# Graph attention edges: 18 of every 64 table gathers done by one-hot products on TensorE

### What does this kernel compute?

```python
h = (x_flat @ W_gat).reshape(M, HEADS, NUM_EXPERTS)          # M = 16384, 4 heads x 4
a_src = (h * att_src).sum(-1)
a_dst = (h * att_dst).sum(-1)
e = leaky_relu(a_src[src] + a_dst[dst], 0.2)
ee = exp(e - segment_max(e, dst)[dst])
alpha = ee / (segment_sum(ee, dst)[dst] + 1e-16)
agg = segment_sum(h[src] * alpha[:, :, None], dst)
```

### What was edited?

Gathers now fetch only the first 46 columns of a chunk. The other 18 come from the copy of the table in SBUF, in three groups of six. Row n of the table lies on partition n >> 7, tile n & 127. VectorE writes for each edge a one-hot row of 512 values (bf16) over n >> 5, ordered as four blocks (tiles of 32) of 128 partitions. TensorE transposes the four blocks, ScalarE copies them out of PSUM, and TensorE multiplies each with 512 columns (32 tiles of 16 values) of the table, which has been split beforehand into three bf16 parts that add up to the float32 value exactly: 4 blocks x 3 parts accumulate in one PSUM bank. ScalarE copies the bank to SBUF. VectorE multiplies by a mask that keeps one of the 32 tiles, sums over them, and recomputes the four `a_src` values from the fetched `h`. A group's selection is followed by the one-hot rows of the same group of the next chunk; both stand between two chunks of the softmax. ScalarE's exponential is now placed among its copies.

```diff
     return v.scalar_tensor_tensor(out, x, 0.2, x, ALU.mult, ALU.max)
 
 
-def edge_softmax(nc, g, q):
+def edge_softmax(nc, g, q, att_src):
 
     C = 64
     NI = ROW // (2 * C)
+    GROUPS, PER_GROUP = 3, 6
+    ON_PE = GROUPS * PER_GROUP
+    BY_DMA = C - ON_PE
+    PARTS, BLOCKS, BANKS = 3, 4, 4
+    LOW = TILES // BLOCKS
+    WIDE = LOW * CH
     with Stage(nc, "edges") as st:
         flat = g.X[:].rearrange("p t d -> p (t d)")
         rows = flat[:, 0:2 * C * TAB].rearrange("p (k c r) -> p k c r", k=2, r=TAB)
...
         last_dst = st.sb("last_dst", [P, HEADS2])
         state = g.GT[:].bitcast(F32)[:, 0:2 * C * ST].rearrange("p (k c r) -> p k c r", k=2, r=ST)
         soft = RunningSoftmax(st, P, C)
+        hot = g.GT[:, 4 * C * ST:4 * C * ST + ON_PE * BLOCKS * P].rearrange("p (t v) -> p t v", v=BLOCKS * P)
...
+        att = st.sb("att", [P, CH])
+        prod = st.sb("prod", [P, PER_GROUP, CH])
...
+        turn_p = [st.ps(f"turn_p{m}", [P, BLOCKS * P], BF16) for m in range(2)]
+        banks = [st.ps(f"bank{m}", [P, WIDE]) for m in range(BANKS)]
...
+                sp.dma_start(att[:], att_src.rearrange("h e -> (h e)").partition_broadcast(P)).then_inc(att_in, 16)
                 sp.sem_inc(stored[0], 16)
                 sp.sem_inc(stored[1], 16)
                 with sp.Fori(0, NI) as i:
...
 
             @block.gpsimd
             def _(pool):
+                nc.gpsimd.iota(nodes_i[:], pattern=[[1, BLOCKS], [BLOCKS, P]], base=-BLOCKS * P // 2,
+                               channel_multiplier=0).then_inc(numbered, 1)
+                nc.gpsimd.iota(lows_i[:], pattern=[[1, LOW]], base=0, channel_multiplier=0).then_inc(numbered, 1)
                 with pool.Fori(0, NI) as i:
                     for k in range(2):
                         pool.wait_ge(idx_ready, 2 * i + k + 1)
                         wait_apart(pool, rows_used, 2 * i + k + 1, passed)
-                        for c in range(C):
+                        for c in range(BY_DMA):
                             nc.gpsimd.indirect_dma_start(
                                 out=rows[:, k, c, :], out_offset=None, in_=q.t_table,
                                 in_offset=bass.IndirectOffsetOnAxis(ap=idx[:, k, c:c + 1], axis=0)).then_inc(gathered[k], 16)
 
+            @block.tensor
+            def _(pe):
+                def turn(n, t):
+                    if t % PER_GROUP == 0:
+                        pe.wait_ge(hot_ready, n * GROUPS + t // PER_GROUP + 1)
+                    for b in range(BLOCKS):
+                        m = nc.tensor.transpose(turn_p[t % 2][:, b * P:(b + 1) * P], hot[:, t, b * P:(b + 1) * P], g.identb[:])
+                    m.then_inc(turned, 1)
+
+                def fetch(n, t, k):
+                    wait_apart(pe, copied, n * ON_PE + t + 1, pe_passed)
+                    pe.wait_ge(fetched_in, n * ON_PE + t + 1)
+                    for b in range(BLOCKS):
+                        for p in range(PARTS):
+                            m = nc.tensor.matmul(banks[(k * ON_PE + t) % BANKS][:], hotT[:, t % 2, b * P:(b + 1) * P],
+                                                 parts[p][:, b * LOW:(b + 1) * LOW, :].rearrange("p t c -> p (t c)"),
+                                                 start=b == 0 and p == 0, stop=b == BLOCKS - 1 and p == PARTS - 1)
+                    m.then_inc(bank_full, 1)
+
+                def two(n, last):
+                    for k in range(2):
+                        for t in range(ON_PE):
+                            if t < ON_PE - 1:
+                                turn(n + k, t + 1)
+                            elif not last or k == 0:
+                                turn(n + k + 1, 0)
+                            fetch(n + k, t, k)
+
+                pe.wait_ge(split, 2 * PARTS - 1)
+                turn(0, 0)
+                with pe.Fori(0, NI - 1) as i:
+                    two(2 * i, False)
+                two(2 * NI - 2, True)
+
             @block.scalar
             def _(act):
-                with act.Fori(0, NI) as i:
+                act.sem_inc(fetched_in, BANKS)
+
+                def turned_out(n, t):
+                    act.wait_ge(turned, n * ON_PE + t + 1)
+                    nc.scalar.copy(hotT[:, t % 2, :], turn_p[t % 2][:]).then_inc(copied, 1)
+
+                def take(n, t, k):
+                    group = n * GROUPS + t // PER_GROUP
+                    if t % PER_GROUP == 0:
+                        wait_apart(act, selected, group + 1, act_passed)
+                    act.wait_ge(bank_full, n * ON_PE + t + 1)
+                    nc.scalar.copy(fetched[:, (k * GROUPS + t // PER_GROUP) % 2, t % PER_GROUP].rearrange("p u c -> p (u c)"),
+                                   banks[(k * ON_PE + t) % BANKS][:]).then_inc(fetched_in, 1)
+
+                def exps(n):
+                    act.wait_ge(diff_ready, n + 1)
+                    nc.scalar.activation(soft.diff[:], soft.diff[:], ACT.Exp).then_inc(exped, 1)
+
+                def two(n, first):
                     for k in range(2):
-                        act.wait_ge(diff_ready, 2 * i + k + 1)
-                        nc.scalar.activation(soft.diff[:], soft.diff[:], ACT.Exp).then_inc(exped, 1)
+                        for t in range(ON_PE):
+                            turned_out(n + k, t)
+                            if t > 0:
+                                take(n + k, t - 1, k)
+                            elif k > 0 or not first:
+                                take(n + k - 1, ON_PE - 1, 1 - k)
+                            if t == 2 and (k > 0 or not first):
+                                exps(n + k - 1)
+
+                two(0, True)
+                with act.Fori(1, NI) as i:
+                    two(2 * i, False)
+                take(2 * NI - 1, ON_PE - 1, 1)
+                exps(2 * NI - 1)
 
             @block.vector
             def _(v):
...
                     fetch(k, k).then_inc(idx_ready, 1)
                 v.wait_ge(own, BEFORE)
 
+                def prepare(n, j):
+                    group = n * GROUPS + j
+                    src = q.src_row.bitcast(I32)[:, ds(n * C + BY_DMA + j * PER_GROUP, PER_GROUP)]
+                    tiles = slice(j * PER_GROUP, (j + 1) * PER_GROUP)
+                    vec.tensor_scalar(place_i[:, 0, :], src, 5, None, ALU.logical_shift_right).then_inc(placed, 1)
+                    vec.tensor_scalar(place_i[:, 1, :], src, LOW - 1, None, ALU.bitwise_and).then_inc(placed, 1)
+                    v.wait_ge(placed, 4 * group + 2)
+                    vec.tensor_copy(place[:], place_i[:]).then_inc(placed, 1)
+                    v.wait_ge(placed, 4 * group + 3)
+                    vec.tensor_scalar(place[:, 0, :], place[:, 0, :], -BLOCKS * P / 2, None, ALU.add).then_inc(placed, 1)
+                    v.wait_ge(placed, 4 * group + 4)
+                    vec.tensor_tensor(mask[:, tiles, :], bc(lows[:], 1, PER_GROUP), bc(place[:, 1, :], 2, LOW),
+                                      ALU.is_equal).then_inc(hot_masked, 1)
+                    for t in range(PER_GROUP):
+                        m = vec.tensor_scalar(hot[:, j * PER_GROUP + t, :], nodes[:], place[:, 0, t:t + 1], None, ALU.is_equal)
+                    m.then_inc(hot_ready, 1)
+                    v.wait_ge(hot_ready, group + 1)
+
+                def select(n, j, k):
+                    group = n * GROUPS + j
+                    at = fetched[:, (k * GROUPS + j) % 2]
+                    to = rows[:, k, BY_DMA + j * PER_GROUP:BY_DMA + (j + 1) * PER_GROUP, :]
+                    v.wait_ge(fetched_in, n * ON_PE + (j + 1) * PER_GROUP + BANKS)
+                    v.wait_ge(hot_masked, group + 1)
+                    vec.tensor_tensor(at, at, bc(mask[:, j * PER_GROUP:(j + 1) * PER_GROUP, :], 3, CH), ALU.mult).then_inc(weighed, 1)
+                    v.wait_ge(weighed, 3 * group + 1)
+                    vec.reduce_sum(to[:, :, 0:CH], at.rearrange("p t u c -> p t c u"), AX.X).then_inc(selected, 1)
+                    v.wait_ge(selected, group + 3)
+                    vec.tensor_tensor(prod[:], to[:, :, 0:CH], bc(att[:], 1, PER_GROUP), ALU.mult).then_inc(weighed, 1)
+                    v.wait_ge(weighed, 3 * group + 2)
+                    vec.reduce_sum(to[:, :, CH:TAB], prod[:].rearrange("p t (h e) -> p t h e", h=HEADS2), AX.X).then_inc(weighed, 1)
+                    v.wait_ge(weighed, 3 * group + 3)
+
                 def chunk(c, k, i, ahead):
                     turn = 2 * i + k
                     link = chain(v, own, turn, PER, BEFORE)
...
                                                    ALU.mult, ALU.add)
                     m.then_inc(starts_used, 1)
                     v.wait_ge(starts_used, turn + 3)
-                    v.wait_ge(gathered[k], 16 * C * i + 16 * C)
+                    v.wait_ge(gathered[k], 16 * BY_DMA * i + 16 * BY_DMA)
                     if ahead:
                         fetch(c + 2, k).then_inc(idx_ready, 1)
```

(50 more changed lines are left out.)

### What did one profiled run look like?

How to read it: one execution, slowest core, us unless ns; L and a number is a source line. 1 busy time by engine, 2 the same in 40 slices (tenths; PEclk the granted TensorE clock), 3 DMA queues, 4 the chain that set the end, 5 groups by cost and what they waited for, 6 DMA issues and landing times. The chain is left out here.

```text
span 8371.5 us, 89833 instructions
## 1 busy us (share of the span) xinstructions
PE 3934.8 (47%) x34493; PEld 2151.6 (26%) x34493; DVE 4223.4 (50%) x7529; ACT 1988.1 (24%) x3044; POOL 2858.0 (34%) x2786
## 2 busy tenths in 40 slices
PE   4839699594458999400000000000000057949998
PEld 2622366321235666300000000000000014833332
DVE  7869788688337888401111111111111246657776
ACT  3514334342235666100000000000000023213332
POOL 0000100000682000177777777777777511000000
PEclk7859899797679999655555555555555578969999
DMA  0000000011200000001001001001001000000000
GB/s 13 2 5 6 28 8 18 23 51 33 32 18 6 2 2 2 35 6 21 16 16 21 16 16 20 16 16 21 16 16 20 11 4 2 3 13 1 1 1 21
DMA packets 147549, 120.72 MB, mean 14 GB/s; under 512 B 81394, under 2 KB 131732, under 8 KB 145364
## 3 DMA queue, kind: packets, MB, share of 16 engines
q1 hardware_dynamic: 65102, 85.65, 3.4%
q0 software_dynamic: 82048, 29.29, 3.4%
q10 hardware_dynamic: 12, 0.39, 0.0%
HBM read 42.67 MB, written 37.86 MB: 10 GB/s over the span
## 5 line engine op out<-in xcount | busy, mean ns | idle before, releaser
L2476 POOL DMA_INDIRECT X<-gat_node_table,edges_idx x2048 | 2166.0, 1058 | 675.6 <-issue 670.4
L572 PE MATMUL gates_gt<-identb,GT 128*128 128x128 bf16 x64 | 6.9, 287 | 3285.6 <-DVE GT L563 3284.6
L572 PEld LDWEIGHTS gates_gt<-identb,GT 128*128 128x128 bf16 x64 | 5.6, 132 | 3286.9 <-DVE GT L563 3284.7
L2500 DVE COPY edges_idx<-X 128x64 int32 (+1 forms) x32 | 6.8, 216 | 1457.3 <-DMA X<-gat_node_table,edges_idx 1457.2
L2485 ACT ACTIVATE edges_diff<-edges_diff 128x512 f32<-128x512 f32 x32 | 20.1, 629 | 2802.5 <-issue 2802.5
L1204 ACT ACTIVATE GT<-attc_sc,attc_nm 128x256 f32<-128x256 f32 x1024 | 399.5, 480 | 78.7 <-issue 48.4
L794 DVE TENSOR_TENSOR expd_act_out<-expd_act_out,expd_h 128x1024 f32<-128x1024 f32 x256 | 312.6, 1221 | 201.6 <-ACT expd_act_out L762 201.6
L2426 DVE TENSOR_TENSOR_SCAN GT<-edges_decay,GT,edges_addend 128x64 f32<-128x64 f32 x640 | 213.1, 377 | 397.0 <-issue 325.9
L1269 DVE TENSOR_REDUCE attc_mx<-attc_sc 128x4 f32<-128x1024 f32 x256 | 313.3, 1224 | 183.2 <-PE attc_sc L1127 101.6
L762 ACT ACTIVATE expd_act_out<-expd_hp 128x1024 f32<-128x1024 f32 x256 | 261.9, 1023 | 526.0 <-PE expd_hp L684 526.0
L1218 ACT ACTIVATE GT<-attc_sct 128x1024 f32<-128x1024 f32 x256 | 262.0, 1024 | 494.6 <-PE attc_sct L1138 312.3
(11 more groups left out here) (713 smaller groups left out, 9173.2 us busy)
## 6 DMA issues: line engine op xcount, KB each, us to landing
X<-gat_node_table,edges_idx POOLq DMA_INDIRECT x2048
gat_states<-GT SPq DMA_DIRECT2D x32, 768.0 KB
XT<-XT SPq DMA_DIRECT2D x32, 256.0 KB
XT<-XT SPq DMA_DIRECT2D x64, 128.0 KB
XT<-XT SPq DMA_DIRECT2D x128, 64.0 KB
gat_starts<-nodes_zeros SPq DMA_DIRECT2D x4, 1088.0 KB
attb_q<-attb_rows SPq DMA_DIRECT2D x256, 2.0 KB
XT<-XT SPq DMA_DIRECT2D x128, 32.0 KB
```

The costliest lines, as they stand in the source:

```text
L2476: nc.gpsimd.indirect_dma_start(out=rows[:, k, c, :], out_offset=None, in_=q.t_table, in_offset=bass.IndirectOffsetOnAxis(ap=idx[:, k, c:c ...
```

### How fast was the old version?

| | before |
|---|---|
| median of 3 runs | 8373.32 us (8368.0 to 8374.67) |
| profiled execution, its own time | 8373.28 us |
| its span in the trace | 8371.5 us |
| busy over the span: TensorE, VectorE, ScalarE, GpSimd | 3934.8, 4223.4, 1988.1, 2858.0 us |
| edge stage: first gather, last scan | 3679.8 us, 6540.2 us |
| TensorE busy and granted clock from 3660 to 6400 us | 0.0 us, 0.50 |
| GpSimd busy, 4200 to 6400 us | 1680.19 of 2200 us |
| VectorE busy, 4200 to 6400 us | 335.89 of 2200 us |

### What was predicted before the run?

GpSimd's gathers were taken to bound the edge stage at 88.8 us a chunk. A period of 70 us saves 19 x 32 = 600 us, less some 30 us at the start: 8373 - 570 gives about 7800 us, range 7640 to 8060.

### Did it help?

The kernel now needs 7.6% more time.

The changed kernel takes 9004.44 us (median of 8 runs, 9001.03 to 9019.69) against 8373.18 us; the ratio is 1.0758, 95% interval 1.0746 to 1.0769. It is 631 us slower where 570 us less was forecast. The profiled execution took 9003.83 us, its span 9002.1 us.

The account below looks back on a forecast made before the run.

Parts of the forecast that it names:

- GpSimd for the limit before: Edge stage before the change: GpSimd's 64 gathers at 1.39 us each take 88.8 us, the period of a chunk.
- the removal of 18 of 64: GpSimd's gathers in the edge stage: 46 left take 63.8 us a chunk, 25 us less, at most 800 us over 32 chunks.
- The sizes of what was added: New work per chunk on other engines: VectorE 32 us beside its 29 us, 61 us together; TensorE 66 us.
- TensorE was put at 66 us a chunk: TensorE in the edge stage: 18 x 12 products of 512 columns, 58 us, and 72 transposes, about 8 us.
- The sum over 32 table tiles: VectorE's selection: each pass over 3072 elements was priced at 3.6 us, from a reduction of 1024 in 1.21 us.
- selections and one-hot rows: VectorE's added work per chunk: six passes 22 us, 18 one-hot rows 4.5 us, some 25 small operations 6 us; 32 us.
- the softmax: VectorE's existing work per chunk, copy and scans included: about 29 us, of which about a dozen are issue gaps between scans.
- The start, put at 30 us: Start of the stage: splitting the table and filling the new pipeline cost some 30 us.
- three engines stand near 64 us: Edge stage after the change, per chunk: GpSimd 63.8 us, VectorE 61 us, TensorE 66 us.
- 70 us together: Period of a chunk after the change: above each of three engines coupled by double buffers, taken as 70 us, saving 600 us.
- a milder rival: VectorE's issue gaps of 1.0 us spread to the new instructions, its chunk 75 to 90 us; slower overall had chance 0.13.
- The rival it named first: TensorE stays at 0.50 clock in the edge stage: chunk about 100 us, kernel about 8750 us; slower overall had chance 0.13.

### Why was the prediction wrong?

**The main cause** is a delay that the forecast did not have. While GpSimd issues indirect gathers one after the other, instructions that TensorE has finished are held up, about 1.4 us for each once the gathers have run for some 20 us (the late phase), and ScalarE gets TensorE's signals that much later. A tile has 32 instructions of TensorE, so in that late phase it takes 44.1 us instead of 2.81. In the loop the tiles of the second group fell into that time: VectorE waited 48 us for them, finished its chunk late, and so freed the row buffer late, for which GpSimd then stood idle some 46 us. A chunk took 106.7 us instead of 89.7, and the kernel 9004.44 us instead of 8373.18. With one gather a chunk instead of 46 and all else in place a chunk took 63.9 us and the kernel 7582.82 us; with as many rows (fixed ones, without the lookup) loaded by SyncE, 7586.98 us.

**What was right.** The forecast took GpSimd for the limit before, at 1.39 us a gather, and the removal of 18 of 64 for worth at most 800 us. With 46 gathers and nothing in their place the kernel took 7574.90 us, 812 us less than the kernel before beside it (798 less than its median).

**The sizes of what was added** were off, but not decisively. TensorE was put at 66 us a chunk and needs 18 x 2.81 = 51 us where nothing holds it up. The sum over 32 table tiles takes VectorE 5.32 us instead of 3.6 (it reads with a stride of 16 values; no run varied it), so selections and one-hot rows take some 36 us a chunk instead of 32; the softmax takes 13 us instead of 29, since its twenty sum scans now follow each other without gaps (5.32 us; they run at the end of GpSimd's idle time and in the first microseconds of the next gathers). The start, put at 30 us, is the term that was furthest off: the first sum scan came 92 us later than before, since the first tiles too came 44 us apart; with one gather a chunk it came no later than before (3769.6 us in both). There the whole came to 63.9 us a chunk, under the 70 forecast.

**The step that failed** is the one from "three engines stand near 64 us" to "70 us together". It took TensorE's prices from stages without gathers and supposed that engines with separate work meet only in buffers. The kernel before had shown that they do not: VectorE's scans, which wait for nothing, started 1.40 us apart beside the gathers (start us, us, operation [idle before]):

```profile
4823.85 2.46 DVE L2426 TENSOR_TENSOR_SCAN GT<-edges_decay,GT,edges_addend 128x64 f32<-128x64 f32 x9 [2.08 <-remote]
...
4837.81 0.38 DVE L2426 TENSOR_TENSOR_SCAN GT<-edges_decay,GT,edges_addend 128x64 f32<-128x64 f32 x1 [1.02 <-issue]
4839.22 0.38 DVE L2426 TENSOR_TENSOR_SCAN GT<-edges_decay,GT,edges_addend 128x64 f32<-128x64 f32 x1 [1.02 <-issue]
```

The forecast saw these gaps, but kept them on VectorE and priced them at 75 to 90 us as a milder rival; the same 1.40 us falls on each of TensorE's 576 instructions of a chunk that is finished in the late phase. That these scans and TensorE's signals are held up by the same thing is inferred from the equal step.

**The rival it named first**, a TensorE held at half clock, is not the cause, though its 8750 us lie near: the granted clock was 0.88 over a stretch of 24 us that TensorE worked through, and 0.61 over 40 us in which it had 5.83 us of work. With one gather a chunk it was 0.90 from 4200 to 5400 us, against 0.76 in the changed kernel. And at the half clock the twelve products of a tile took 5.3 us (4988.96 to 4994.24) instead of 2.75, which is 2.5 of the 44 us. Nor is the order of ScalarE's work: with ScalarE's exponential placed ten tiles later a chunk still took 97.9 us, and the wait had only moved.

**The shared port.** In the Trainium skill's page "SBUF — State Buffer" (section "Who interferes with whom") the only contention between engines at that memory is the port pair that VectorE and GpSimd share, and TensorE and ScalarE never wait on anyone. Here TensorE's finished work is held up by GpSimd's gathers, 44.1 us a tile against 2.81. TensorE has no part in that port pair, so the rule would give no delay here, and the measurement decides; what it is that the two engines share, no run shows.

### What carries over to other kernels?

Before work is moved to another engine beside a stream of GpSimd gathers, look for gaps between instructions that wait for nothing in that stage, and price the new work by its number of instructions as well as by its busy time. If engines must work beside it, fewer instructions cost less (8077.99 us with a third of the products, against 9004.44), and loads from SyncE's queue, where the addresses allow it, cost far less (7586.98 us, with fixed rows). Where a trace puts a wait down to a transfer that was over long ago, compare the time at which the producer finished with that at which the consumer started: the signal itself may be late.

### What did the runs show of the hardware?

- Beside GpSimd's indirect gathers each instruction that TensorE finishes is held up by 1.38 to 1.40 us (44.10 us for 32, 22.39 us for 16); VectorE's scans, in the kernel before, start 1.40 us apart. With gathers of 32 rows instead of 128 it is still 44.83 us for 32, though GpSimd then issues one every 1.17 us.
- It sets in some 20 us after the gathers begin (23 us in one chunk of the loop), as if something filled up, and ends 6 us after the last one there. In the kernel before, where gathers never pause, VectorE's first 28 instructions after a wait of 44 us took 11 us, with one gap of 2.08 us, and the gaps of 1.0 us began only then: an engine's own idle time seems to count too, which was not tested. ScalarE's signals to TensorE passed in 0.15 us at the same time.
- What fills up no run here shows. The Trainium skill's page "NOTIFIC — the notification-queue block" (section 7.1, on overflow) says that the block that writes instruction records has an internal pipeline which pushes back on its producers; a cost for each instruction, in order, would fit that, but was not tested. The profiled execution (9003.83 us) lies among the timed ones (9001.03 to 9019.69 us), each of which has a span and a granted clock on record, so all seem to have been recorded; whether an execution without records has the delay stays open.
